# Cross-attention with quantised probabilities: the value products of a chunk moved behind both products for the row maxima

## What was changed

In each chunk TensorE now issues the scores, then all the products for the row maxima of the chunk, and then the value products. Before, the value products stood between those of the even and those of the odd slot. No instruction and no wait is added or taken away.

```diff
                         scores(g, sides[u], qbs[u], c, pos % 2, fresh)
-                        for i in A_SLOTS[2 * c]:
+                        for i in A_SLOTS[2 * c] + A_SLOTS[2 * c + 1]:
                             maxima(m * 2 + k, sides[k], qbs[k], i)
                         if c >= LP:
                             if c == LP and isinstance(tile, int) and tile == 0:
                                 pe.wait_ge(vq_ok, pair * VBLK + VBLK)
                                 apart(pe)
                             if c == LP and not fresh:
                                 pe.wait_ge(o_used, item * 2)
                             values(g - LP, (pos - LP) % NRB, sides[u], c - LP)
                         elif not fresh:
                             values(g - LP, (pos - LP) % POS % NRB, sides[0] if u == 1 else side_before, c - LP + NC)
-                        for i in A_SLOTS[2 * c + 1]:
-                            maxima(m * 2 + k, sides[k], qbs[k], i)
```

## What the kernel has to compute

```python
attn = jnp.einsum('bhqd,bhkd->bhqk', q, k)
attn = jax.nn.softmax(attn.astype(jnp.float32), axis=-1)
attn = _fq_unsigned(attn, axis=-1)      # round(attn / s) * s, s = max over the row / 255
out = jnp.einsum('bhqk,bhkd->bhqd', attn, v)
```

## Where the time went without the edit

| | |
|---|---|
| time, median of 3 runs | 7215.86 us (7215.35 to 7224.93) |
| profiled execution | 7223.36 us, span 7221.5 us |
| busy over the span: TensorE, VectorE, ScalarE, GpSimd | 89%, 88%, 82%, 75% |
| busy in 3500 to 4500 us of the span | 922.29, 969.76, 964.49, 893.59 us |
| VectorE, reduce of one maxima product (L1149) | x9653, mean 646 ns |
| ScalarE, exponential of one chunk (L944) | x4600, mean 1197 ns |
| granted TensorE clock, 3500 to 4500 us | 0.99 of full speed |

### One profiled run, no edit

One profiled execution on the slowest core, in us unless ns is written; L12 is line 12 of the kernel. 1 busy time (PEld: TensorE's weight loads), 2 busy tenths in 40 slices (PEclk: granted clock), 3 DMA queues, 4 the chain that ended last, 5 costly groups with the idle time before them and its releaser, 6 DMA issues.

```text
span 7221.5 us, 209590 instructions
## 1 busy us (share of the span) xinstructions
PE 6402.2 (89%) x59278; PEld 3721.7 (52%) x60277; DVE 6347.6 (88%) x12042; ACT 5893.4 (82%) x10343; POOL 5421.0 (75%) x5955
## 2 busy tenths in 40 slices
PE   4776799999999999999989999999899999983999
PEld 3665355555554555555545554555455555542776
DVE  3999899999999999999999999999999999993111
ACT  2222599999999999999999999999999999992222
POOL 0554598989998999889989998999899989980000
PEclk9888799999999999999999999999999999995999
DMA  2999666566556556655565566556655665552000
GB/s 75 252 264 246 149 117 120 114 133 116 116 116 132 117 117 114 133 118 116 113 130 117 117 114 134 116 116 113 130 118 119 112 135 116 116 115 58 3 3 3
DMA packets 2774704, 859.89 MB, mean 119 GB/s; under 512 B 2631094, under 2 KB 2750502, under 8 KB 2774310
## 3 DMA queue, kind: packets, MB, share of 16 engines
q1 hardware_dynamic: 2774438, 856.68, 58.2%
HBM read 125.66 MB, written 79.54 MB: 28 GB/s over the span
## 4 chain that ended last, share of the span: by engine, by line
ACT 35%; PE 22%; issue 18%; DVE 9%; ACTq 2%; SPq 1%; POOL 1%; DMA 1%; DVEq 0%; POOLq 0%; another core or an unknown queue 0%
ACT R L944 34%; DVE MX L1149 8%; PE PS L707 6%; PE PS L717 5%; PE PS L812 4%; PE PS L828 3%; PE PS L726 2%; ACT OA L926 1%; ACTq L943 1%; SPq L455 1%; PE PS L820 1%; POOL RB L570 1%; DMA VS<-v_values 0%; ACTq L926 0%; PE PS L791 0%
## 5 line engine op out<-in xcount | busy, mean ns | idle before, releaser
L1149 DVE TENSOR_REDUCE MX<-PS 128x1 f32<-128x482 f32 (+1 forms) x9653 | 5546.2, 646 | 129.2 <-PE PS L707 128.7
L944 ACT ACTIVATE R<-PS,BS 128x1024 uint8<-128x1024 f32 (+1 forms) x4600 | 5395.3, 1197 | 155.7 <-PE PS L717 143.6
L570 POOL TENSOR_SCALAR RB<-X 128x1024 bf16<-128x1024 uint8 x4600 | 4752.3, 1049 | 612.5 <-PE PS L726 372.2
L707 PE MATMUL PS<-arena,QP 128*128 128x482 bf16 (+1 forms) x9653 | 3505.8, 370 | 152.8 <-DVE MX L1149 75.3
L717 PE MATMUL PS<-arena,QP 128*128 128x512 bf16 (+1 forms) x8201 | 2512.5, 378 | 123.9 <-issue 98.5
L726 PEld LDWEIGHTS PS<-VB,RB 128*128 128x128 bf16 x36800 | 1578.6, 96 | 1061.8 <-ACT OA L926 244.4
L726 PE MATMUL PS<-VB,RB 128*128 128x32 bf16 x36800 | 1635.4, 177 | 204.4 <-ACT OA L926 165.2
L707 PEld LDWEIGHTS PS<-arena,QP 128*128 (+1 forms) x9653 | 914.7, 96 | 1041.8 <-DVE MX L1149 613.5
L717 PEld LDWEIGHTS PS<-arena,QP 128*128 (+1 forms) x9200 | 661.3, 97 | 794.9 <-ACT R L944 563.7
L944 ACT ACTIVATION_READ_ACCUMULATOR R<-PS,BS 128x1 f32 x4600 | 979.8, 213 | 0.0
L1265 DVE SCALAR_TENSOR_TENSOR VS<-PS,VS 128x176 f32<-128x176 f32 x234 | 93.8, 401 | 418.1 <-ACT VS L972 418.1
(11 more groups left out here) (115 smaller groups left out, 2309.9 us busy)
## 6 DMA issues: line engine op xcount, KB each, us to landing
k_parts<-arena SPq DMA_DIRECT2D x45, 1024.0 KB, 5.4
X<-R SPq DMA_TRANSPOSE x2300, 3.0
VS<-v_values SPq DMA_DIRECT2D x45, 576.0 KB, 5.9
arena<-k_parts SPq DMA_DIRECT2D x44, 526.0 KB, 3.9
arena<-k_parts SPq DMA_DIRECT2D x40, 578.5 KB, 4.1
arena<-in_ctx SPq DMA_DIRECT2D x45, 512.0 KB, 6.2
v_values<-arena SPq DMA_DIRECT2D x45, 512.0 KB, 6.9
QP<-q_parts SPq DMA_DIRECT2D x9, 800.0 KB, 5.3
```

The lines of the kernel that those rows point to most:

```text
L570: pool.tensor_scalar(RB[h][:, :].rearrange("w (b j q) -> w b j q", b=4, j=2), TT[s][:, at:at + CH // 2].bitcast(U8).rearrange("w (b q j) - ...
L707: nc.tensor.matmul(bank(4 + i % 3)[:, 0:n], QP[:, bass.ds(qb, P)], KT[:, side * NK + at:side * NK + at + n], start=True, stop=True).then_i ...
L944: nc.scalar.activation(R[k % RING][:, at:at + w], bank(2 * slot, 2)[:, 0:w], ACT.Exp, bias=BS[:, u, 0:1], scale=BS[:, u, 1:2], accum_out=Z ...
L1149: nc.vector.tensor_reduce(MX[:, par * DA + d:par * DA + d + 1], ap, axis=A_AXIS, op=ALU.max).then_inc(a_used, 1)
```

## A guess before measuring

VectorE and ScalarE were taken as almost full, with TensorE's order deciding who starves. A gain of 0.35 us per item over 200 items, 70 us in all, with no cost subtracted, gave 7146 us, range 7100 to 7205.

## Timing with the edit

Run time stayed within half a per cent, down by 0.26%.

| | before | after |
|---|---|---|
| time, median | 7216.96 us (13 runs, 7210.7 to 7226.38) | 7199.22 us (13 runs, 7192.89 to 7204.6) |
| ratio after / before, 95% interval | | 0.9974 [0.9967, 0.9981] |
| span of the profiled execution | 7221.5 us | 7192.3 us |

A forecast was written before the change was run, and what follows sets the result against it.

The forecast's parts named there:

- the 70 us that were forecast: Attention loop: of VectorE's 112.4 us of waits, 0.35 us per item over 200 items counted as gained.
- the mechanism at chunk 9: Chunk 9: two maxima products move ahead of the stop at the values; VectorE's 0.23 us gap goes, 0.4 us to spare.
- the step from the wait to the time: Attention loop: VectorE's wait, 0.56 us per item, was counted as 0.35 us per item of kernel time, 70 us in all.
- the cost was named and not subtracted: Where VectorE is behind: values no longer fill the bank wait, next scores up to 0.2 us later, ScalarE may wait longer.
- the way to the other side: Every chunk: paired products tie TensorE to VectorE's bank releases, ScalarE sets the item, 0.2 us by 200 items, 7256 us; slower 0.12.

## Afterwards

### Why the prediction was wrong: the wait went, but its engine did not set the time alone

**Where the 18 us come from.** The kernel became 18 us faster (0.9974, interval 0.9967 to 0.9981) because of chunk 9 alone. With the new order in this chunk and the old one in the other 22 the kernel took 7185.09 us (0.995 [0.9933, 0.9966]); with the old order in this chunk and the new one in the others 7243.97 us (1.003 [1.0018, 1.0042]). The whole change is the sum of a gain of 0.5% at chunk 9 and a cost of 0.2 to 0.3%, most of which sits around the start of an item. Of the 70 us that were forecast, chunk 9 gave about half, since ScalarE then set the pace, and the cost took half of that again. The measured 7199 us lies inside the stated range of 7100 to 7205 us by the width of the range, not by the working.

**Right: the mechanism at chunk 9.** It was forecast that VectorE runs dry there, since TensorE stood at the value products, waiting for ScalarE to read out the old item's sums, with two maxima products behind them; and that these would now go out before the stop and leave no gap. From chunk 9's first product to its second VectorE took 1.043 us before and takes 0.564 us now, the pace of undisturbed products (0.566 us). The Trainium skill says in "PSUM — Partial Sum Buffer" (Engine vs sequencer instructions) that matmuls start and complete in program order; the trace agrees, as the two products behind the waiting values started 0.21 us after them (4020.98 and 4021.19) and not when their banks came free (about 4020.19 and 4020.77, by VectorE's four reduces in 2.33 us from 4019.03).

**Wrong: the step from the wait to the time.** The forecast divided VectorE's listed waits, 112.4 us, by 200 items, which is 0.56 us each, and counted 0.35 us as gained, 70 us in all. The 200 are waits, and their window holds 175 items; at chunk 9 the list has 69.4 us, 0.40 us per item. So the size of the wait was read about right, if by luck. (ScalarE's 0.65 us per item comes from the same division; at the start of an item, new pairs of heads left out, the trace has 0.48 us.) The step that failed is the next one, that this wait is worth as much in time, as if VectorE set the whole item. Ending the wait was worth 0.479 us per item to VectorE (0.40 us of listed idle, and 0.08 us by which the records of undisturbed neighbours overlap), yet the item became only 0.094 us shorter (28.210 to 28.116 us; by 200 items 19 us, for 18 us measured). With the new order in chunk 9 alone, without the cost that is told below, it became 0.161 us shorter (28.049 us). VectorE gave back 0.375 us between chunk 9 and chunk 20. It needs 1.13 us for two products, ScalarE 1.18 us for a chunk, and TensorE makes one pair of products per chunk of ScalarE. So VectorE, earlier by 0.479 us, catches up with the feed, and from there on it goes at ScalarE's pace: from chunk 15 to 20 it starts each chunk's first product 0.40 us after TensorE does, as soon as it is there. Before, it came out of chunk 9 so late that it had just enough backlog to run freely up to chunk 20 (0.54 us there).

That ScalarE is what held the gain was tried by lightening it. With the sums of the exponentials left out in chunks 10 to 20 (1.09 us per chunk for 1.18 us) the changed kernel took 7131.01 us (0.9877 [0.9861, 0.9894] of the kernel before), and VectorE's late slowing was gone: 13.028 us for the 23 products behind chunk 9's second, where the changed kernel takes 13.404 us. The kernel before with the same lightening stayed where it was: 7222.88 us against 7223.37 us (1.0002 [0.9992, 1.0012]). In the old order, then, ScalarE set the chunks up to 9 and VectorE those from 9 to the end of the item; in the new one ScalarE sets nearly all up to 20. The second path was shorter than the first by 0.16 us per item, or 0.09 us with the cost below in it, and that, not the wait, was the size of the gain.

**Wrong: the cost was named and not subtracted.** The forecast said that where VectorE is behind, the values no longer fill TensorE's wait for a bank, and the next scores come up to 0.2 us later; the sum left it out, so this term stood at nothing. It is real: 0.141 us at the start of an item. Around chunk 21 VectorE has three products and the item's maximum and factors to work out, and falls behind (0.80 and 0.76 us from one product to the next, for 0.566 us). This is chunk 22 and the start of the next item in the kernel before and in the changed kernel:

```profile
4008.09 0.38 PE L707 MATMUL PS<-arena,QP 128*128 128x482 bf16 x1 [0.19 <-DVE MX L1149]
...
4008.30 0.35 PE L726 MATMUL PS<-VB,RB 128*128 128x32 bf16 x8
...
4008.84 0.38 PE L707 MATMUL PS<-arena,QP 128*128 128x482 bf16 x1 [0.18 <-DVE MX L1149]
...
4009.05 0.59 PE L717 MATMUL PS<-arena,QP 128*128 128x512 bf16 x2
...
4009.68 1.20 ACT L944 ACTIVATE R<-PS,BS 128x1024 uint8<-128x1024 f32 x1 [0.33 <-PE PS L717]
```

```profile
4016.10 0.38 PE L707 MATMUL PS<-arena,QP 128*128 128x482 bf16 x1 [0.37 <-DVE MX L1147]
...
4016.32 0.35 PE L726 MATMUL PS<-VB,RB 128*128 128x32 bf16 x8
...
4016.74 0.60 PE L717 MATMUL PS<-arena,QP 128*128 128x512 bf16 x2
...
4017.38 1.20 ACT L942 ACTIVATE R<-PS,BS 128x1024 uint8<-128x1024 f32 x1 [0.65 <-PE PS L717]
```

In the changed kernel TensorE waits for VectorE before the second maxima product, and only then come the values and the next item's first scores, 0.64 us after that product started, for which ScalarE stands idle 0.65 us. In the old order the values were done during that wait, and the scores came 0.21 us after the second product: with chunk 9 alone in the new order ScalarE goes from chunk 22 to the next item's chunk 0 in 1.348 us, with all chunks in it in 1.489 us. With the old order put back in chunks 21, 22, 0 and 1 the kernel took 7189.51 us (0.9957 [0.9942, 0.9972]), near chunk 9 alone. With it put back in chunk 22 alone it stayed at 7201.0 us: chunks 0 to 2 gave back half (3.639 us for 3.564 us), and what was left of it, 0.04 us per item, does not show in the median.

**Wrong: the way to the other side, in part.** It held that the pairs tie TensorE to VectorE's bank releases in every chunk, so that ScalarE sets the item and the kernel is slower, 7256 us. ScalarE does set the item, but not through the pairs: with the products apart again in all chunks but 9, VectorE's 23 products behind chunk 9's second took 13.354 us, with the pairs 13.404 us. Most of the cost of the order arises where VectorE is behind.

**Why the profile hid it.** VectorE looks full in the changed kernel. Here is the busy time in 2500 to 3500 us (columns: PE, PEld, DVE, ACT and POOL busy, granted clock, DMA share, GB/s), first of the changed kernel, then of the same with the lighter ScalarE:

```profile
2500.00:3500.00 1000.00, 951.83 (x9666) 494.61 (x9842) 995.01 (x1879) 976.32 (x1701) 908.56 (x1030) 1.00 0.62 119
```

```profile
2500.00:3500.00 1000.00, 953.54 (x9793) 464.15 (x9971) 994.22 (x1902) 956.66 (x1327) 916.13 (x1041) 1.00 0.63 121
```

VectorE is busy 995 us of 1000 in both, but does 1,879 instructions in the one and 1,902 in the other. The records of its neighbouring reduces overlap (0.65 us each at a pace of 0.566 us), so that a delay of some hundredths of a microsecond per product makes no gap. The Trainium skill's "Perfetto Trace Analysis" (Identifying the Most-Contended Engine) has the engine with the highest occupancy optimised first. That would be VectorE here; measured, it was lightening ScalarE, the lower of the two, that brought 0.9% more than the change alone (7199.22 to 7131.01 us). So the engine with the lower share can be the one that holds the time: at 99.5 and 97.6% the two take turns in setting it.

What stays open: the part of the order's cost that is left outside chunks 21 to 1. The two kernels with the old order there and with it everywhere but in chunk 9 (0.9957 and 0.995) can't be told apart by their intervals. What a lighter VectorE would bring in the changed kernel was not tried.

### What to carry to other kernels

Where two engines are nearly full and a third feeds both in one order, follow each engine's path around one period before a wait is counted as gain: a wait taken from one engine is worth only as much as the other engine's path is shorter, here 0.16 us of 0.48 us, and 0.09 us with the cost of the new order. Look at starts (the time from one instruction to the next of its kind, by its position in the period), not at busy shares or at idle times: a pace that changes from 0.566 to 0.59 us is a wait. And an order that helps where one engine is stopped may cost where another is behind, so change the order at that place alone and time it.

### What the runs showed of the hardware that was not expected

ScalarE's running sum costs less than the record of its write-out says: that instruction is shown with 0.22 us on average (4,600 of them in the changed kernel), but leaving the sum out brings consecutive exponentials of 1,024 columns from 1.181 to 1.091 us, 0.09 us per chunk. The rest overlaps its neighbours: in the changed kernel one write-out starts at 4014.49, before the exponential ahead of it ends (4013.40 plus 1.25 us), and the next exponential starts at 4014.58, before the write-out ends.
